# Two reorderings in the self attention of a perceiver block: GpSimd's second norm ahead of its scatters, and the last group's output ahead of the preceding group's tail

**Trace summary.** One profiled execution on the slowest core, in us unless ns is written; L12 is line 12 of the kernel. 1 busy time (PEld: TensorE's weight loads), 2 busy tenths in 40 slices (PEclk: granted clock), 3 DMA queues, 4 the chain that ended last, 5 costly groups with the idle time before them and its releaser, 6 DMA issues. The chain is left out here.

```text
span 1694.6 us, 43188 instructions
## 1 busy us (share of the span) xinstructions
PE 1643.0 (97%) x13976; PEld 1431.9 (85%) x13976; DVE 1110.2 (66%) x2446; ACT 1001.5 (59%) x2547; POOL 906.5 (53%) x1072
## 2 busy tenths in 40 slices
PE   7999999999999999999999999999999999997998
PEld 5888888888888898988888888888887788884987
DVE  6677767676766777667667677767676587772222
ACT  5656566666666666666566656566665577771221
POOL 4828273645546373728282827373644577774233
PEclk9999999999999999999999999999999999997999
DMA  4414141323323241414150514241422366763592
GB/s 179 132 41 118 53 115 65 99 71 87 90 68 100 58 107 51 121 37 128 37 137 24 135 49 109 60 114 59 112 79 56 115 191 202 217 193 124 194 338 73
DMA packets 128538, 183.82 MB, mean 108 GB/s; under 512 B 29961, under 2 KB 77837, under 8 KB 128081
## 3 DMA queue, kind: packets, MB, share of 16 engines
q1 hardware_dynamic: 123376, 170.06, 35.1%
q0 software_dynamic: 4480, 12.14, 1.9%
q10 hardware_dynamic: 608, 0.66, 0.1%
HBM read 147.31 MB, written 37.04 MB: 109 GB/s over the span
## 5 line engine op out<-in xcount | busy, mean ns | idle before, releaser
L387 POOL TENSOR_TENSOR prob<-prob,rinv 128x512 f32<-128x512 f32 x224 | 229.4, 1045 | 456.0 <-DVE rinv L601 455.9
L712 PE MATMUL s_bank<-ct,qu 128*128 128x258 f32 x3072 | 424.5, 287 | 3.9 <-ACT prob L486 1.9
L712 PEld LDWEIGHTS s_bank<-ct,qu 128*128 128x128 f32 x3072 | 391.4, 189 | 25.1 <-ACT prob L486 11.4
L712 PE MATMUL u_bank<-pt,cs 128*128 128x512 f32 x1536 | 378.6, 395 | 0.3 <-ACT pt L454 0.3
L486 ACT ACTIVATE prob<-s_bank,negmax 128x257 f32<-128x257 f32 x512 | 241.4, 474 | 223.5 <-DVE negmax L597 213.6
L712 PEld LDWEIGHTS u_bank<-pt,cs 128*128 128x128 f32 x1536 | 279.7, 188 | 58.6 <-ACT pt L454 0.5
L597 DVE TENSOR_REDUCE negmax<-s_bank 128x1 f32<-128x257 f32 x512 | 205.3, 418 | 80.0 <-PE s_bank L712 80.0
L593 DVE TENSOR_SCALAR u<-u_bank,c_last_group 128x512 f32<-128x512 f32 x128 | 96.2, 751 | 181.7 <-ACT u L475 181.7
L475 ACT ACTIVATE u<-u_bank,c_last_group 128x512 f32<-128x512 f32 x128 | 88.1, 688 | 149.6 <-PE u_bank L712 149.6
L370 POOL TENSOR_TENSOR craw<-craw,clast 128x512 f32<-128x512 f32 x128 | 172.0, 1349 | 8.0 <-DMA clast<-in_ctx 8.0
L380 POOL TENSOR_TENSOR cs<-craw,cs 128x512 fp32r<-128x512 f32 x128 | 170.5, 1332 | 10.3
(11 more groups left out here) (196 smaller groups left out, 2575.2 us busy)
## 6 DMA issues: line engine op xcount, KB each, us to landing
ct_raw<-in_ctx_t SPq DMA_DIRECT2D x128, 258.0 KB, 2.7
craw<-in_ctx SPq DMA_DIRECT2D x128, 256.0 KB, 3.5
w_expert<-in_w_ffn SPq DMA_DIRECT2D x32, 768.0 KB, 6.6
clast<-in_ctx SPq DMA_DIRECT2D x128, 128.0 KB, 3.7
buf_d<-empty_rows SPq DMA_DIRECT2D x16, 642.5 KB, 6.2
rows<-buf_d SPq DMA_DIRECT2D x32, 257.0 KB, 3.5
v_d<-v_sb SPq DMA_DIRECT2D x16, 272.0 KB, 4.2
v_bd<-v_d SPq DMA_DIRECT2D x64, 68.0 KB, 2.3
```

The source lines that it names most:

```text
L387: pool.tensor_tensor(half, half, rinv[:, b % 2, :].unsqueeze(2).broadcast_to([P, RT, P]), ALU.mult).then_inc(p_scaled, 1)
L712: mm = pe.matmul(out, w, m, start=first and i == 0, stop=last and i == len(terms) - 1)
```

**Old kernel.**

- median of 3 runs: 1696.65 us (1694.21 to 1699.59)
- the profiled execution: 1696.37 us, span of its trace 1694.6 us
- busy share of the span, TensorE / VectorE / ScalarE / GpSimd: 97% / 66% / 59% / 53%
- granted TensorE clock, mean: 0.99
- stretch 1350 to 1520 us, in self attention: TensorE / VectorE / ScalarE / GpSimd busy: 159.06 / 133.23 / 128.36 / 130.64 of 170 us
- norm 2 on ScalarE (L1178), start in two successive rounds: 1453.84, 1466.73 us
- last scatter of self attention issued; first DMA of the experts stage: 1555.27, 1561.08 us

**Computes.**

```python
x = x + cross_attention(layernorm(x), ctx_1024)
# self attention
q, k, v = (heads(layernorm(x) @ W + b) for W, b in ((Wq, bq), (Wk, bk), (Wv, bv)))
attn = softmax(q @ k.T * (1.0 / np.sqrt(hd)) + bias)
x = x + (attn @ v) @ Wf + bf
# experts
xt = layernorm(x).reshape(T, H)
probs = softmax(xt @ w_router)
top1 = argmax(probs)
onehot = one_hot(top1, E)
pos = cumsum(onehot, axis=0)[arange(T), top1] - 1
accepted = pos < C
slot = where(accepted, top1 * C + pos, E * C)
buf = zeros((E * C + 1, H)).at[slot].set(xt)
# per expert: silu(buf @ w_gate) * (buf @ w_up) @ w_down, back to the rows, times the gate
x = x + out_tok
```

**Modification.** On GpSimd, `rstd_2(r)` (second norm of group r) now stands between `slots(r - 2)` and `scatter(r - 2)`. For the last group (r = 15) the turn of its output, its copy, the output product and the residual are issued ahead of pieces of group 14: TensorE turns and projects group 15 around `turn_2(14)` and before `router(14)`, ScalarE copies it before `copy_xt2(14)`, VectorE does `residual(15)` before `choose(14)`. Two of the four filler matmuls that followed `count(14)` now stand before it, and the other two before `turn_o(15)`. No arithmetic changes.

```diff
@@ GpSimd
                 if 0 <= r - 2 < G:
                     slots(r - 2)
-                    scatter(r - 2)
                 if 0 <= r < G:
                     rstd_2(r)
+                if 0 <= r - 2 < G:
+                    scatter(r - 2)
@@ ScalarE
                 if 0 <= r + 1 < G:
                     copy_v(r + 1)
+                if r == G - 1:
+                    copy_ot(r)
                 if 0 <= r - 1 < G:
                     copy_xt2(r - 1)
                 if 1 <= r + 2 < G:
                     norm_1(r + 2)
-                if 0 <= r < G:
+                if 0 <= r < G - 1:
                     copy_ot(r)
@@ VectorE
                 if 1 <= r + 2 < G:
                     xt_low(r + 2)
+
+                if r == G - 1:
+                    residual(r)
                 if 0 <= r - 1 < G:
                     choose(r - 1)
-                if 0 <= r < G:
+                if 0 <= r < G - 1:
                     residual(r)
@@ TensorE
+                if r == G:
+                    keep_busy(pe, q_b, ident, 2)
                 if r == G + 1:
                     keep_busy(pe, q_b, ident, 1)
                 if 0 <= r - 2 < G:
                     count(r - 2)
-                if r == G:
-                    keep_busy(pe, q_b, ident, 4)
                 if 0 <= r + 1 < G:
                     values(r + 1)
...
                     mix(r, 0)
                     mix(r, 1)
+                if r == G - 1:
+                    keep_busy(pe, q_b, ident, 2)
+                    turn_o(r)
                 if 0 <= r - 1 < G:
                     turn_2(r - 1)
+                if r == G - 1:
+                    out_project(r)
                 if 0 <= r + 1 < G:
                     scores(r + 1)
-                if 0 <= r < G:
+                if 0 <= r < G - 1:
                     turn_o(r)
...
-                if 0 <= r < G:
+                if 0 <= r < G - 1:
                     out_project(r)
```

**Predicted.** It took TensorE to bound self attention's rounds, waiting for normalised rows behind GpSimd's shift, and GpSimd to bind at the end. Gains of 6.2 and 4.6 us made 10.8, shaded to 10: 1686.5 us, range 1682 to 1692.5.

**Effect.** The edit hardly moved the run time (+0.32%).

The changed kernel takes 1702.79 us (median of 20 runs, 1695.83 to 1706.92) against 1696.18 us for the kernel before on the same chips; the ratio is 1.0032 (95% interval 1.0023 to 1.0042). The profiled execution of the changed kernel took 1706.70 us, near the top of that spread; its span is 1704.9 us, 10.3 us over the 1694.6 us of before, so its single events weigh more than in a median run.

A forecast was written before the change was run, and what follows sets the result against it.

The forecast's parts named there:

- 0.48 us a round, 6.2 us in all: Self attention: with the second norm ahead, rounds fall from about 12.9 to 12.4 us, 6.2 us over 13 rounds.
- TensorE's wait for the normalised rows: Self attention: TensorE's one regular wait, 9.3 us in 12, behind GpSimd's shift; 0.64 us a round was to go.
- GpSimd's new idle 0.99 us: GpSimd, each self-attention round: with its slots done at 1462.02, it idles 0.99 us until the second norm's statistics come.
- its waits ahead of the subtractions: GpSimd in self attention: 14.4 us in 28 waits, about 1.0 us a round, were to absorb the new idle time.
- a loop over two rounds: Self attention: later subtraction pushes ScalarE's exponential, query bias, key spreading and norm; followed over two rounds, giving 12.4 us.
- the end, 4.6 us: Last group: residual 5.0 us earlier, then GpSimd's queue binds, ending at about 1551.6 against 1556.2; 4.6 us kept.
- The prediction's way to slower: GpSimd's idle 0.99 us lengthens all 13 rounds, 12.9 us less the end's 4.6, giving 1705 us; slower had chance 0.04.

**Why the prediction of 10 us faster was wrong.**

**Main cause.** With GpSimd's second norm ahead of its scatters (the two indirect DMAs of a group), the scatters go out about 3 us closer to the store of v: 2.4 and 1.0 us ahead of it instead of 5.5 and 4.1 us. There their two transfers of 128 rows, the 768 KB of an expert's weights and the 272 KB store of v meet on the same DMA engines. The store took 6.5 us to land instead of 4.2 (medians), and the loads that wait for it followed it by up to 9.4 us (6.3 before). TensorE then waited for v, 9.9 us in six waits between 1330 and 1560 us (1.0 us in two before), 4.83 of them ahead of the last group's product. With GpSimd's part of the change alone the kernel took 1702.45 us (ratio 1.0035); with the whole change but the weights issued behind the loads of v, 1691.33 us (ratio 0.9975), and the store landed in 3.3 us. That one moved DMA turned a loss of 0.32% into a gain of 0.25%. The last group's reorder alone, with no DMA moved, gave 1693.16 us (ratio 0.9977): so even undisturbed, GpSimd's new order added little or nothing to the gain of the end.

**The largest pieces are stalls and the clock behind them.** In the profiled execution two rounds (from one store of v to the next) took 18.43 and 20.31 us. The engine's rows in the second one: the router's eight matmuls, which have no wait between them in the program, broke after two.

```profile
1486.62 0.31 PE L1484 MATMUL bank<-w_r,xt 128*128 128x32 f32 x2
1490.23 1.49 PE L1484 MATMUL bank<-w_r,xt 128*128 128x32 f32 x6 [3.30 <-issue]
```

Busy time by stretch of that round (length; TensorE, its weight load, VectorE, ScalarE, GpSimd busy; granted clock, DMA share, GB/s):

```profile
1483.44:1486.62 3.18, 3.18 (x136) 2.72 (x137) 1.66 (x5) 1.47 (x3) 3.02 (x7) 1.00 1.00 219
1486.62:1490.23 3.61, 0.31 (x4) 0.20 (x3) 2.28 (x4) 0.70 (x2) 2.82 (x4) 0.98 0.97 363
1490.23:1499.16 8.93, 8.93 (x42) 8.21 (x43) 3.41 (x11) 3.01 (x9) 2.03 (x8) 0.63 0.50 132
```

The DMA engines were full (share 1.00 and 0.97) up to and through the stall; after it the granted clock averaged 0.63, so the engine ran for much of these 8.93 us at the lower of its two levels (1.2 GHz), and the output product took 3.6 us against 1.89. The other round's stall, 2.75 us in the middle of the scores' matmuls, was followed by 9.16 us at 0.63 too. One packet of the instruction queue was among the transfers of each long stall, but undisturbed rounds have one every 7 to 8 us as well, so that TensorE waited for its instructions is possible and not shown. Stalls of 2.75 to 3.63 us were seen only with scatters and weights together close ahead of the store; between 1402 and 1545 us there was none over 0.3 us in the changed kernel without the scatters' bytes, and none over 1.6 us with the weights behind. The Trainium skill ("Runtime: NRT & Kernel Launch", Instruction fetch mechanics) says that each sequencer fetches its next block of instructions through a DMA queue of its own while it executes, with a cost that is mostly hidden; if that is what stalled here, it was not hidden in this trace; no run here shows it.

**Step that failed first: what the move does to the transfers.** The prediction followed only semaphores and engine time. It costed the scatters at the 3.24 us that they take of GpSimd and gave their bytes no cost wherever they go out, though the rounds of self attention already used the DMA engines at a share of 0.62 to 0.74. The runs showed a store 2.3 us later at the median, with the waits and stalls above.

**Step that failed second: 0.48 us a round, 6.2 us in all.** TensorE's wait for the normalised rows did go, as predicted (9.3 us, now 0.6), but without any collision the full round still took 12.87 us against 12.91, and from group 0 to group 13 the new order gained 1.5 us without the scatters' bytes (165.99 against 167.48), not 6.2. The prediction had GpSimd's new idle 0.99 us absorbed by its waits ahead of the subtractions, and got a round of 12.4 us from a loop over two rounds. Those waits did go (0.88 us a round), but the wait for the statistics stayed at 1.02 us in every round.

The traces show a loop over one round that closes at that length. In the changed kernel without the scatters' bytes GpSimd goes from the start of the second norm (1462.55) through scatters, first norm, bias, sum and subtractions without waiting for another engine, to 1472.97: 10.42 us. VectorE's `cand`, a step of the choice of an expert that takes 0.23 us elsewhere, took 0.98 us and ended 0.09 us after those subtractions. From their end it was 2.43 us through the choice, the residual and the statistics to the next second norm on GpSimd. Together that is 12.85 us. With the first norm pulled ahead of the scatters as well, the same two pieces were 11.17 (0.75 of it a wait for the first norm's statistics) and 2.44 us, together the 13.61 us that the round had grown to. So GpSimd's subtractions themselves held up the statistics that GpSimd then waited for. That VectorE was held by them is read from the times that agree in all these rounds; no run took the two apart.

**What held in part: the end, 4.6 us.** From norm 2 of group 13 to the last scatter it was 36.93 us before. The last group's part alone took 32.94 us, 4.0 us less, and gave a ratio of 0.9977 (3.9 us). The whole change with the weights behind took 32.29 us, 4.6 us less; that this equals the prediction is in part luck, since it also has the weights moved, and without the scatters' bytes the whole change saved 2.6 us there (32.27 against 34.87). In the changed kernel the late v took it all back: 37.94 us.

**The slower side.** The prediction's way to slower was that the idle 0.99 us lengthens every round, to 1705 us. It named the right part (GpSimd's order), and 1705 is close to the 1702.79 us measured, but that is luck: the idle time did not lengthen the rounds (12.87 us without the collision), the traffic did. Its chance of 0.04 for slower rested on having only that one way.

**What to carry to other kernels.**

When an operation that starts a DMA is moved, draw the transfers of the round as well as the engines: which bytes go out in the few microseconds ahead of the transfer that someone waits for. Put bulk loads that nobody needs soon behind the small store that the next step needs; in the changed kernel that was worth about 10 us by the ratios (1.0032 to 0.9975). And before a wait is booked as a gain, look for every closed loop through the busiest in-order engines: on GpSimd, at 11.85 us of work in a round of 12.87, an operation pulled ahead of its input only changed the name of the wait. Look at durations too: an operation that takes four times as long as elsewhere may be held by another engine, without a wait in the profile.

**What the runs showed of the hardware.**

- A 272 KB store landed after 3.3 us at the median with the scatters close ahead and the weights behind it, after 4.1 us with the weights ahead and no scattered bytes, after 4.2 us with both ahead but the scatters 4 to 5.5 us off, and after 6.5 us with both close ahead. The Trainium skill ("DMA: Bandwidth & Descriptors", Queues, rings and completion order) says that each DMA engine takes turns between the queues that have work for it, packet by packet, and consumes the descriptors of one ring in order; the traces agree in so far as the store was slow only behind the weights of its own queue with the scatters' queue active beside them. How the time was shared among them no run here shows.
- TensorE stopped for 2.75 to 3.63 us inside a series of matmuls that has no wait in it, while the DMA share was 0.83 to 0.97. The round with the 3.30 us stall took 7.4 us more than 12.9, so the idle time is under half of the loss; the lower clock afterwards (0.63 over 8.93 us) and a wait of 1.58 us for v ahead of it stand beside it.
- VectorE's `cand`, an operation on 64 elements a partition, took 0.23 us in the kernel before and 0.98 and 2.42 us where GpSimd's subtractions ran beside it, each time ending 0.08 to 0.10 us after them.
- Two indirect DMAs of 128 rows keep GpSimd for 3.24 us from the end of the slots' last operation in the order before, with bytes to move or without.
